# Scan passes of a Mamba block: gating, Silu, GpSimd's input pairs and the carried state put in other places

## The diff under test

In an odd pass, the units of GpSimd's pairs are scanned over both channel halves in one instruction, as in an even pass. For that, ScalarE makes the first decay of the second half apart ("first", behind "add" in its list), GpSimd multiplies it with the last state of the pass before ("carry", at the head of its list), and adds the product to the first element of each input that it made ("edge", behind each input). GpSimd's pairs are 2, 5, 6, 7 in place of 2, 4, 5, 7. The input buffers are six in place of four. The lists are put in another order: join behind the first scan, stats before the third, x and z behind the ninth decay, "direct" late and rank behind the second pair's sums. The residual's matmul stands ahead of the wait for the gating.

```diff
-INPUTS = 4
+INPUTS = 6
-POOL_MADE = (2, 4, 5, 7)
+POOL_MADE = (2, 5, 6, 7)
 TENSOR_ORDER = (
-    ("last sums", 14), ("last sums", 15), ("project", 0), ("sums", 0), ("sums", 1), ("direct", 0), ("turn", 0),
-    ("conv", 0), ("conv", 1), ("gate", 0), ("rank", 0), ("sums", 2), ("sums", 3), ("dt", 0), ("sums", 4), ("sums", 5),
-    ("sums", 6), ("sums", 7), ("sums", 8), ("sums", 9), ("sums", 10), ("sums", 11), ("sums", 12), ("sums", 13))
+    ("last sums", 14), ("last sums", 15), ("project", 0), ("sums", 0), ("sums", 1), ("turn", 0), ("conv", 0), ("conv", 1),
+    ("gate", 0), ("sums", 2), ("sums", 3), ("rank", 0), ("dt", 0), ("sums", 4), ("sums", 5), ("sums", 6), ("sums", 7),
+    ("sums", 8), ("sums", 9), ("direct", 0), ("sums", 10), ("sums", 11), ("sums", 12), ("sums", 13))
 SCALAR_ORDER = (
-    ("decay", 0), ("decay", 1), ("keep", 0), ("decay", 2), ("decay", 3), ("decay", 4), ("add", 0), ("root", 0),
-    ("decay", 5), ("norm", 0), ("turn", 0), ("decay", 6), ("decay", 7), ("decay", 8), ("decay", 9), ("decay", 10),
-    ("x", 0), ("z", 0), ("tables", 0), ("decay", 11), ("rank", 0), ("decay", 12), ("decay", 13), ("mag", 0),
-    ("decay", 14), ("relu", 0), ("over", 0), ("decay", 15), ("small", 0), ("square", 0), ("under", 0), ("big", 0),
+    ("decay", 0), ("decay", 1), ("keep", 0), ("decay", 2), ("decay", 3), ("add", 0), ("first", 0), ("decay", 4),
+    ("root", 0), ("decay", 5), ("norm", 0), ("turn", 0), ("decay", 6), ("decay", 7), ("decay", 8), ("x", 0), ("z", 0),
+    ("tables", 0), ("decay", 9), ("rank", 0), ("decay", 10), ("decay", 11), ("mag", 0), ("decay", 12), ("relu", 0),
+    ("over", 0), ("decay", 13), ("small", 0), ("square", 0), ("decay", 14), ("under", 0), ("decay", 15), ("big", 0),
     ("log", 0))
 VECTOR_ORDER = (
-    ("input", 0), ("scan", 0), ("scan", 1), ("join", 0), ("input", 1), ("input", 3), ("scan", 2), ("stats", 0),
-    ("scan", 3), ("root", 0), ("scan", 4), ("scan", 5), ("input", 6), ("scan", 6), ("scan", 7), ("scan", 8), ("scan", 9), ("scan", 10), ("scan", 11), ("scan", 12), ("scan", 13), ("scan", 14), ("scan", 15),
-    ("soft", 0), ("soft", 1), ("soft", 2), ("soft", 3), ("u", 0))
+    ("input", 0), ("scan", 0), ("join", 0), ("scan", 1), ("input", 1), ("stats", 0), ("scan", 2), ("root", 0),
+    ("scan", 3), ("scan", 4), ("scan", 5), ("input", 3), ("input", 4), ("scan", 6),
+    ("scan", 7), ("scan", 8), ("scan", 9), ("scan", 10), ("scan", 11), ("scan", 12), 
+    ("scan", 13), ("scan", 14), ("scan", 15), ("soft", 0), ("soft", 1), ("soft", 2), ("soft", 3), ("u", 0))
 POOL_ORDER = (
-    ("input", 2), ("read", 0), ("input", 4), ("input", 5), ("read", 1), ("read", 2), ("read", 3), ("read", 4),
-    ("input", 7), ("read", 5), ("read", 6), ("read", 7))
+    ("carry", 0), ("input", 2), ("edge", 2), ("read", 0), ("input", 5), ("edge", 5), ("input", 6), ("edge", 6), ("read", 1),
+    ("read", 2), ("input", 7), ("edge", 7), ("read", 3), ("read", 4),
+    ("read", 5), ("read", 6), ("read", 7))
...
+def joined(k, n):
+
+    return k % CHUNKS == 0 or n // PAIR in POOL_MADE
+
+
+def fenced(k, n):
+
+    return not joined(k, n) and n + DECAYS < UNITS and joined(k, n + DECAYS)
...
+        if what == "first" and k % CHUNKS:
+            a.wait_ge(self.f["u"], k + 1)
+            if k >= CHUNKS:
+                a.wait_ge(s["carry"], k // CHUNKS)
+            c = NCH - 1
+            a.activation(m.first_step[:], step_of(m, k)[:, c, 0:1], ACT.Copy).then_inc(s["step"], 1)
+            a.wait_ge(s["step"], k // CHUNKS + 1)
+            a.activation(m.first[:], m.w.a[:, k // CHUNKS, c], ACT.Exp, scale=m.first_step[:]).then_inc(s["first"], 1)
...
+    def carry_over(self, g, k):
...
+        g.wait_ge(s["first"], k // CHUNKS + 1)
+        g.wait_ge(s["state"], k * UNITS)
...
+        g.tensor_tensor(m.carry[:, late], m.first[:, late], last[:, late], ALU.mult).then_inc(s["carry"], 1)
+
+    def add_carry(self, g, k, p):
...
+        g.wait_ge(s["carry"], k // CHUNKS + 1)
+        g.wait_ge(s["input_g"], made_by(k, p)[1])
+        g.tensor_tensor(edge, edge, m.carry[:, PAIR * p:PAIR * (p + 1)], ALU.add).then_inc(s["edge"], 1)
...
     def project(self, pe, k):
         m, s = self.m, self.s
+        pe.wait_ge(self.f["bc_out"], min(k + 2, PASSES))
+        if k >= 1:
+            pe.wait_ge(s["added"], k)
+        pe.matmul(self.half(NARROW, 1), self.chip.ident[:], self.residual(k).rearrange("p t d -> p (t d)"),
+                  start=True, stop=False)
         pe.wait_ge(s["gated"], k + 1)
```

More of the change, by code:

```diff
@@ L1334, in __init__ @@
             chip.bank[:, WIDE, :].rearrange("p (c t) -> p c t", c=NCH)
+        self.first_step, self.first, self.carry = sb("first_step", [P, 1]), sb("first", [P, DS]), sb("carry", [P, DS])
         self.read = sb("read", [P, READS, PAIR, NCH, CH])
@@ L1349, in u_of, with lanes @@
     return m.turns[:, (k + 1) % 2]
-def lanes(run):
-    return run.rearrange("p (n c t) -> p n c t", n=PAIR, c=NCH)
+def lanes(run, n=PAIR):
+    return run.rearrange("p (n c t) -> p n c t", n=n, c=NCH)
 def over_channels(rep, p):
@@ L1409, in __init__ @@
         self.f = {n: chip.sem("mf_" + n) for n in names}
-        names = ("written", "kept", "decay", "input_v", "input_g", "half", "state", "read", "read_v", "summed", "gated", "projected",
+        names = ("written", "kept", "decay", "input_v", "input_g", "half", "step", "first", "carry", "edge", "state", "read", "read_v", "summed", "gated", "projected",
                  "added")
@@ L1558, in decay @@
         for c in range(NCH):
-            first = 1 if c > 0 and k % CHUNKS == 0 else 0
+            first = 1 if c > 0 and joined(k, n) else 0
             last = a.activation(self.half(DECAY + at % DECAYS, c)[:, first:], step_of(m, k)[:, c, first:], ACT.Exp,
@@ L1600, in scan @@
         v.wait_ge(s["decay"], at + 1)
-        if k % CHUNKS == 0:
+        if k % CHUNKS and joined(k, n):
+            v.wait_ge(s["edge"], k // CHUNKS * len(POOL_MADE) + POOL_MADE.index(p) + 1)
+        if joined(k, n):
             run = slice(n % PAIR * NCH * CH, (n % PAIR + 1) * NCH * CH)
+            before = m.state[:, p, run.start + CH - 1:run.start + CH] if k % CHUNKS else 0.0
             v.tensor_tensor_scan(m.state[:, p, run], self.chip.bank[:, DECAY + at % DECAYS, :],
-                                 m.inp[:, (k * PAIRS + p) % INPUTS, run], 0.0, ALU.mult, ALU.add).then_inc(s["state"], 1)
+                                 m.inp[:, (k * PAIRS + p) % INPUTS, run], before, ALU.mult, ALU.add).then_inc(s["state"], 1)
             return
-        fence = n >= UNITS - DECAYS and k < PASSES - 1
+        fence = fenced(k, n)
         for c in (1, 0):
@@ L1617, in scan @@
         if fence:
-            v.wait_ge(s["half"], k // CHUNKS * DECAYS + n - (UNITS - DECAYS) + 1)
+            each = [i for i in range(UNITS) if fenced(k, i)]
+            v.wait_ge(s["half"], k // CHUNKS * len(each) + each.index(n) + 1)
             last = self.fence(v, at)
@@ L1631, in scan_pool @@
             self.make_input(g, k, p, m.u_kept[:, k % 2]).then_inc(s["input_g"], 1)
+        if what == "carry" and k % CHUNKS:
+            self.carry_over(g, k)
+        if what == "edge" and k % CHUNKS:
+            self.add_carry(g, k, p)
         if what == "read" and not own_last(k, p):
             self.read_out(g, k, p).then_inc(s["read"], 1)
+    def carry_over(self, g, k):
+        m, s = self.m, self.s
+        last = lanes(m.state[:].rearrange("p q r -> p (q r)"), DS)[:, :, NCH - 1, CH - 1]
+        g.wait_ge(s["first"], k // CHUNKS + 1)
+        g.wait_ge(s["state"], k * UNITS)
+        if k >= CHUNKS:
+            g.wait_ge(s["edge"], k // CHUNKS * len(POOL_MADE))
+        late = slice(PAIR * POOL_MADE[0], DS)
+        g.tensor_tensor(m.carry[:, late], m.first[:, late], last[:, late], ALU.mult).then_inc(s["carry"], 1)
+    def add_carry(self, g, k, p):
+        m, s = self.m, self.s
+        edge = lanes(m.inp[:, (k * PAIRS + p) % INPUTS])[:, :, NCH - 1, 0]
+        g.wait_ge(s["carry"], k // CHUNKS + 1)
+        g.wait_ge(s["input_g"], made_by(k, p)[1])
+        g.tensor_tensor(edge, edge, m.carry[:, PAIR * p:PAIR * (p + 1)], ALU.add).then_inc(s["edge"], 1)
     def read_out(self, eng, k, p):
@@ L1666, in project @@
         m, s = self.m, self.s
+        pe.wait_ge(self.f["bc_out"], min(k + 2, PASSES))
[3 more added lines that the diff above has]
+                  start=True, stop=False)
         pe.wait_ge(s["gated"], k + 1)
-        pe.wait_ge(self.f["bc_out"], min(k + 2, PASSES))
         for t in range(CT):
             at = k % CHUNKS * CH + t * P
-            pe.matmul(self.half(NARROW, 1)[:, t * D:(t + 1) * D], self.chip.ident[:], self.residual(k)[:, t, :],
-                      start=True, stop=False)
             for c in range(NCH):
                 last = pe.matmul(self.half(NARROW, 1)[:, t * D:(t + 1) * D], m.xs[:, c, at:at + P],
-                                 m.w.out_w[:, k // CHUNKS, c, :], start=False, stop=(c == NCH - 1))
```

(1 more changed line is left out.)

## The computation

```python
x = silu(conv(x) + cb);  x_dbl = einsum('bld,ed->ble', x, xp_w)
dt = softplus(einsum('blr,dr->bld', x_dbl[..., :64], dtp_w) + dtp_b)
Bc, Cc = x_dbl[..., 64:80], x_dbl[..., 80:]
A = -exp(A_log)
def step(hstate, inp):
    dt_i, B_i, C_i, x_i = inp
    dA = exp(dt_i[..., None] * A)
    hstate = dA * hstate + (dt_i * x_i)[..., None] * B_i[:, None, :]
    y = einsum('bdn,bn->bd', hstate, C_i)
    return hstate, y
y = (ys + Dp * x) * silu(z)
h = einsum('ble,de->bld', y, out_w)        # added to the residual
```

## Where the time went without the edit

| what | value |
|---|---|
| time, median of 3 runs | 602.13 us (600.98 to 602.5) |
| profiled execution, its own time | 602.04 us |
| its span on the slowest core | 600.2 us |
| VectorE busy | 468.2 us (78%) |
| TensorE matmul busy | 367.3 us (61%) |
| ScalarE busy | 301.4 us (50%) |
| GpSimd busy | 275.9 us (46%) |
| scans of an even pass, 512 wide | x64, 74.6 us, mean 1207 ns |
| scans of an odd pass, 256 wide | x128, 85.0 us, mean 729 ns |
| reads on GpSimd | x62, 145.2 us, mean 2355 ns |
| inputs on GpSimd | x32, 75.1 us, mean 2349 ns |

### One profiled run, no edit

One profiled execution on the slowest core, in us unless ns is written; L12 is line 12 of the kernel. 1 busy time (PEld: TensorE's weight loads), 2 busy tenths in 40 slices (PEclk: granted clock), 3 DMA queues, 4 the chain that ended last, 5 costly groups with the idle time before them and its releaser, 6 DMA issues. The chain is left out here.

```text
span 600.2 us, 6710 instructions; the slowest of 8 cores (590.5 to 600.2 us)
## 1 busy us (share of the span) xinstructions
PE 367.3 (61%) x1568; PEld 213.5 (36%) x1568; DVE 468.2 (78%) x1171; ACT 301.4 (50%) x679; POOL 275.9 (46%) x166
## 2 busy tenths in 40 slices
PE   7299894895946287786978787786867220000323
PEld 3155562573434154434454454444332120000111
DVE  4489994595660969899798979899897679998565
ACT  1389793341246486786859496876852320000022
POOL 3401800800420597869799797969794200001000
PEclk8689896896987598899979697899988755555555
DMA  4696000000001707080621617080710000000000
GB/s 111 165 288 141 4 2 2 0 1 1 1 1 21 261 3 280 1 248 35 194 89 35 248 10 272 3 280 1 227 56 1 1 11 1 9 9 5 0 1 9
DMA packets 24588, 45.41 MB, mean 76 GB/s; under 512 B 8039, under 2 KB 14308, under 8 KB 24420
## 3 DMA queue, kind: packets, MB, share of 16 engines
q1 hardware_dynamic: 22724, 43.84, 23.4%
q10 hardware_dynamic: 1824, 1.14, 1.0%
HBM read 42.49 MB, written 0.39 MB: 71 GB/s over the span
## 5 line engine op out<-in xcount | busy, mean ns | idle before, releaser
L1643 POOL TENSOR_TENSOR m_read<-m_state,m_c_rep 128x1024 f32<-128x1024 f32 x62 | 145.2, 2355 | 10.6 <-DVE bank L1624 3.8
L1528 PE MATMUL bank<-m_read,ident 128*128 128x512 f32 x256 | 129.6, 657 | 26.5 <-POOL m_read L1643 26.5
L1561 ACT ACTIVATE bank<-bank,w_a 128x256 f32<-128x256 f32 (+1 forms) x256 | 101.6, 454 | 30.4 <-DVE bank L1863 13.9
L1586 POOL TENSOR_TENSOR m_inp<-m_u_kept,m_b_rep 128x1024 f32<-128x1024 f32 x32 | 75.1, 2349 | 52.7 <-ACT m_u_kept L1547 47.9
L1613 DVE TENSOR_TENSOR_SCAN m_state<-bank,m_state,m_inp 128x256 f32<-128x256 f32 x128 | 85.0, 729 | 7.7 <-ACT bank L1561 7.0
L1604 DVE TENSOR_TENSOR_SCAN m_state<-bank,m_inp 128x512 f32<-128x512 f32 x64 | 74.6, 1207 | 16.6 <-ACT bank L1561 16.3
L1528 PEld LDWEIGHTS bank<-m_read,ident 128*128 128x128 f32 x256 | 52.4, 210 | 86.9 <-issue 52.4
L556 ACT ACTIVATE s_prob<-bank,s_least 128x512 f32<-128x512 f32 x64 | 43.6, 687 | 10.7 <-DVE s_least L483 6.1
L2244 PE MATMUL bank<-db_follow,db_below 77*77 77x512 f16 x2 | 1.3, 634 | 72.2 <-DVE db_follow L2187 70.1
L483 DVE TENSOR_REDUCE s_least<-bank 128x1 f32<-128x512 f32 x64 | 41.2, 681 | 3.2 <-PE bank L431 3.2
L1586 DVE TENSOR_TENSOR m_inp<-bank,m_b_rep 128x1024 f32<-128x1024 f32 x32 | 38.3, 1218 | 2.0 <-DMA m_b_rep<-m_rows 0.7
(11 more groups left out here) (439 smaller groups left out, 754.7 us busy)
## 6 DMA issues: line engine op xcount, KB each, us to landing
m_b_rep<-m_rows SPq DMA_DIRECT2D x32, 512.0 KB, 7.1
m_c_rep<-m_rows SPq DMA_DIRECT2D x32, 512.0 KB, 9.3
w_taps<-in_mb_conv SPq DMA_DIRECT2D x1, 2048.0 KB
w_in_w<-in_mb_in SPq DMA_DIRECT2D x1, 1024.0 KB
s_k<-kparts SPq DMA_DIRECT2D x6, 128.0 KB, 2.5
w_out_w<-in_mb_out SPq DMA_DIRECT2D x1, 512.0 KB
s_q<-qparts SPq DMA_DIRECT2D x3, 128.0 KB, 2.4
s_q<-qparts ACTq DMA_DIRECT2D x3, 128.0 KB, 3.9
```

The source lines that it names most:

```text
L1528: done = pe.matmul(self.chip.bank[:, SUM, :], self.chip.ident[:], m.read[:, q % READS, n % PAIR].rearrange("p c t -> p (c t)"), start=(n = ...
L1561: last = a.activation(self.half(DECAY + at % DECAYS, c)[:, first:], step_of(m, k)[:, c, first:], ACT.Exp, scale=m.w.a[:, k // CHUNKS, c, n ...
L1586: return eng.tensor_tensor(lanes(m.inp[:, q % INPUTS]), u.unsqueeze(1).broadcast_to([P, PAIR, NCH, CH]), over_channels(m.b_rep, p), ALU.mult)
L1643: return eng.tensor_tensor(m.read[:, q % READS], lanes(m.state[:, p]), over_channels(m.c_rep, p), ALU.mult)
```

## Measured

The kernel now needs 3.4% more time.

The changed kernel took 621.87 us (median of 4 runs, 619.83 to 625.21) against 602.08 us before: a ratio of 1.0337 (95% interval 1.0302 to 1.0373), so 19.8 us slower. In some executions of these kernels the cores of one die were granted a lower TensorE clock than the others and took longer; the ratios leave those executions out.

A forecast was written before the change was run, and what follows sets the result against it. It took VectorE as nearly full in scan passes, with late decays and GpSimd's first read adding delay. Three odd passes lose 4 us, the last about 1 us, four even gain 2 us: +3 us, 605 us, range 592 to 614.

The forecast's parts named there:

- That chain: Odd passes: carry holds GpSimd's first input about 3 us, its first read ends 3 to 4 us later, delaying sums before turn.
- the convolution behind the turn: Odd passes: the late first read, needed for first sums (3.78 us) before the turn, takes back the convolution's gain from earlier gating.
- the credit for a Silu that comes earlier: Odd passes: gating one scan earlier takes about 2 us off the delay of "first" behind "add"; pass still 1.4 us longer.
- gain about 0.5 us each: Even passes: earlier Silu, less the longer stretch behind the reload, gains only about 0.5 us each; four gain 2 us.
- The longer tail behind the table reload: Two more decays follow the reload: u 14.6 us after it; before, logarithm ended at 9.6 us, u some 1.9 us later.
- The credit against it: Even passes: removing "direct" from before the turn and gating earlier should bring Silu forward by about 3.5 us.
- The last pass: The last odd pass, which GpSimd ends late, was to lose about 1 us.
- the forecast's 1.3 us for each of four odd passes: VectorE, odd passes: one full scan (1.14 us) replaces two half scans (1.30 us); eight units give 1.3 us, less two fences.

## Review

### Why the prediction was right in direction and wrong in size

The prediction said 605 us, 592 to 614; the kernel took 621.87 us, up from 602.08. So "slower" was right and the size was not: +3 us forecast, +19.8 us measured.

**The main cause of the measured loss is a held engine in the odd passes.** GpSimd's list begins with the carry, which needs a small ScalarE result ("first") that stands behind the add to the residual. So GpSimd's first input starts 6.3 us after u instead of 2.9, its first read ends 3.7 us later, and TensorE, whose list has the first sums ahead of the turn, sits idle for 6.1 us. With "first" alone moved ahead of the add, the kernel took 609.52 us, 12.4 us less, all of it in the odd passes and behind the last u. With the carry left where it is but the turn moved ahead of those sums, it took 611.04 us, 10.8 us less. Two different cuts of the same chain give back 11 to 12 of the 20 us. Between passes whose convolution took 3.72 us, an odd pass fell from 36.56 us to 33.65 to 33.68 us with "first" moved: 2.9 us each, 8.7 us in three, and what follows the last u fell by 3.6 us.

**That chain was foreseen; its size was not.** The prediction had the first read 3 to 4 us later (3.7 us measured) and h, the input of the convolution, held by the first sums, but priced an odd pass at 1.4 us more. The three measured ones took 4.2, 5.0 and 2.1 us more, 11.3 us in all against 4 us forecast. Two terms were wrong. One is the convolution behind the turn, counted at the old speed. It took 3.72 us in every pass before on the slowest core, and 5.45 and 5.80 us in two of the three odd passes after: 3.8 us of the 7.3 us that the forecast lacked. The other is the credit for a Silu that comes earlier: an odd pass that is only 1.4 us longer, with a tail forecast at some 3 us longer, needs a table reload about 1.7 us earlier. In the odd pass whose convolution took 3.72 us it came only 0.1 us earlier, and that pass still took 36.56 us where about 35.5 us were forecast.

**A slow convolution went into the pass at full price.** In the seven passes on the slowest core of the changed kernel, five convolutions took 5.44 to 6.04 us, 9.9 us more than at 3.72 us, of 19.6 us between the two spans. Its odd passes took 36.56 us with the fast convolution and 38.31 and 38.64 us with the slow one; its later even passes 32.67 us, and 34.39 and 34.75 us. In pass 3 before, the granted clock was 0.50 (1.2 GHz) from 305.0 to 311.0 us and 1.00 (2.4 GHz) from 311.1 to 315.3 us, when the convolution ran; after, it was 0.50 from 310.0 to 323.6 us, through the sums and most of the convolution. The Trainium skill, "TensorE: Matmul & The Clock Gate", section "What's actually happening", says that the array's clock is halved by default and that activity releases it; the trace agrees, with the two levels above. Why the clock rose too late is not shown. The idle time ahead of the first sums (6.1 us after, 0.6 us before) doesn't settle it: pass 5 of the changed kernel had the same 6.1 us and a convolution of 3.72 us, pass 4 had 2.5 us and one of 5.44 us, and the first sums ran at 0.50 in pass 3 of both kernels (3.78 us each). What the change took away between these sums and the turn is "direct": in pass 3 before it ran for 1.9 us there while the clock was still 0.50. No run put it back alone. With "first" moved, four of the seven convolutions on the slowest core still took 5.5 to 5.6 us, so this part of the loss stayed.

**The even passes: the step "gain about 0.5 us each" failed.** They lost 6.4 us in all. The longer tail behind the table reload was right: from the end of the reload to the end of u it took 14.4 us (15.0 less the reload's 1.28, plus u's 0.70), against 14.6 forecast. The credit against it was too large: the reload was to start 3.5 us earlier and started only 1.6 us earlier on average (21.3 to 19.7 us after u). Of the missing 1.9 us, 1.5 us are again the slow convolution, 5.4 to 6.0 us in three of the four even passes. In the one with the fast convolution the reload started 2.5 us earlier, and the pass took 32.67 us where it had taken 31.95: even there it lost 0.7 us. Taken alone, in the kernel before, the Silu behind the ninth decay cost 5.2 us (607.97 against 602.73).

**The last pass** was forecast at 1 us more; what follows the last u took 3.0 us more. With "first" moved ahead, that difference was gone (168.0 us behind the last u, 168.6 before, 171.6 after).

**The two edits touch each other through new waits.** With the Silu put back behind the eleventh decay in the changed kernel, each tail was some 3 us shorter. The shorter tail leaves TensorE less time for the last sums, with "direct" now among them; the join, now one scan earlier, waits for them, and the carry waits behind the join. On two cores of that kernel whose clock never stood at 0.81 the join waited 9.2 and 11.2 us, against 4.4 us at most in the changed kernel, and GpSimd's first input of an odd pass started 7.1 to 8.7 us after u, against 6.3 us. They ended after 604.0 and 616.5 us. The measured time, 620.81 us, is that of cores at a lower clock, so the gain of 1.1 us that it shows is not what the edit is worth. The same holds for the kernel with "first" moved ahead of the add as well: 612.43 us, with 606.8 us and a join that waited 24.0 us on a core at 0.81, but 588.8 to 605.1 us and joins that waited 3.6 to 11.8 us on the four cores without such stretches. And it holds for that kernel with the join put back behind the second scan and "direct" ahead of the turn: 604.14 us, with 591.2 to 601.7 us and joins that waited 4.0 to 5.3 us on its eight cores, none of which has such a stretch.

**What stays open:** 12.4 us for the held carry and 5.2 us for the Silu leave 2.2 of the 19.8 us, but this is only a sum of two runs: the 5.2 us were measured in the kernel before, where every convolution of the slowest core took 3.72 us, and the slow convolutions had no run of their own. What the shorter tail is worth in the changed kernel at an equal clock is open too. That the full scans of GpSimd's pairs save VectorE time is seen in the trace only: the scans of the odd passes came to 85.0 us of busy time before and to 43.5 + 39.5 = 83.0 us after, while VectorE's waits for decays grew from 23.3 to 42.7 us; the forecast's 1.3 us for each of four odd passes would have been 5.2 us, and the 2.0 us seen can't be traced to the end of a pass. What they would bring in a list without the new waits was not run.

### What to carry to other kernels

In a kernel of fixed lists, price a small new operation by what it waits for and by what stands behind it on every engine down the chain, not by its 0.2 us. Where the rows show TensorE at both clock levels, price a group of matmuls on the path at both (3.72 and up to 6.0 us here), also when the edit seems only to move other work. And set two kernels side by side only on cores with the same granted clock: here one program ended after 588.8 us on one core and after 606.8 us on another, and a difference of 1.1 us between two kernels was one between two clocks as well.

### What the runs showed of the hardware

The same 16 matmuls of the convolution took 3.72 us or 5.4 to 6.3 us, by the clock that they met. With "direct" put back ahead of the turn and the join behind the second scan (604.14 us), the convolution took 3.72 us in every pass on all eight cores; with these two left as the change has them (612.43 us), it took 5.5 to 6.3 us in some passes of each core. It was not "direct" alone that brought the clock up there: in pass 3 the first sums ahead of it already ran at 1.00 (1.98 us, where they took 3.78 us at 0.50). And it is no guarantee: in the kernel before, where "direct" stands ahead of the turn too, two convolutions on core 3 took 5.4 us, while all on the slowest core took 3.72 us.

A slow convolution doesn't always cost its price. With "first" ahead of the add and the Silu behind the eleventh decay, core 3 had convolutions of 5.7 to 6.0 us in six of seven passes and still took 33.05 us for an odd pass and 31.7 us for an even one; in the changed kernel, with its longer tail, a slow one made its pass as much longer (1.7 to 2.1 us).

Cores that run the same program were granted different clocks: in the kernel that took 612.43 us, 0.751 on core 4, which ended after 606.8 us, and 0.779 on core 3, after 588.8 us. On core 4 a stretch in which TensorE was never idle (7.5 us) had a granted clock of 0.81 on average, and where a convolution fell into such a stretch its 16 matmuls took 4.49 us. Four of the cores of that trace had none, core 3 among them.

The table reload took 1.28 us and the next decay began 0.01 us after it (326.72 + 1.28, then 328.01). The Trainium skill, "ScalarE: Activation LUTs", section "What ACT_TABLE_LOAD costs", gives about 1283 ns for the load, which the trace shows, and about 1380 ns more for a drain, which it doesn't show: z ended at 326.70 and the load began at 326.72.
